# First layer of a two-layer block on Trainium2: part of the row fetches moved from GpSimd's indirect gathers to SyncE's DMAs at register positions

## The chip, the cores and the metric

One Trainium2 chip, one of its cores, one launch. The metric is the device time in microseconds (us). The kernel before took 780.52 us, the median of 3 runs from 779.7 to 783.94. Engines are named as in the profile: PE (TensorE's matmuls), PEld (its weight loads), DVE (VectorE), ACT (ScalarE), POOL (GpSimd) and SP (SyncE). SPq, POOLq and so on are the instructions that an engine's own sequencer carries out: register work, waits and DMA issues.

## The reference, cut to what matters

Input x has 16 batches of 256 positions with 256 features. The first layer adds to each row a product with one of up to 32 matrices, picked by the position alone (the same pick in every batch), and the layer after it is a mixture of 8 experts with one expert per row:

```
w = ctx[itok]                                 # one 256 x 256 matrix for each position s
x = x + einsum('bsd,sod->bso', layernorm(x), w)
x = x + experts(layernorm(x))                 # top-1 of 8, gelu, scaled by the gate
x = x + cross_attention(layernorm(x), ctx)
x = x + nvfp4_ffn(layernorm(x))
```

The change lies in the fetching of x's rows for the second line. All later parts are the same before and after.

## The kernel before, in words

**How the first layer is tiled.** Positions that share a matrix must meet in one matmul. DVE and PE sort the 256 positions by itok at run time and pad them, which gives 38 chunks (NCH) of 8 position slots (JS). A chunk has 128 rows: partition 16j + b holds batch b of the position in slot j. Four chunks make a group, so there are 10 groups (NG), of which the last has two chunks. The table idxu holds for each chunk one row number of x per partition: 256 b + position. idxf holds the same numbers as floats.

**Where rows come from.** POOL fetches chunk u of group g with one indirect DMA of 128 rows of 1 KB into xg[g % 4][:, u] (line 514). Four groups fit (NXG = 4). Groups 0 to 3 are fetched as soon as the table is ready. Group g + 4 is fetched when group g has been consumed: line 532 waits for the semaphore s_x1, which DVE raises twice a group (line 1617). Between two groups' fetches POOL also writes the rows of the group before out to the experts' lists in HBM, again with one indirect DMA per chunk (scatter, line 521). It can do so once DVE has computed the places (line 1661).

```
for g in range(NG):
    if g:
        scatter(g - 1)
    if g + NXG < NG:
        pool.wait_ge(s_x1, 2 * g + 2)
        gather(g + NXG)
scatter(NG - 1)
```

**Who uses them.** DVE runs the order written at lines 1666 to 1680. In stage g it adds the first half of group g (sums(g, 0), lines 1616 and 1617), takes the statistics of group g + 2 (stats1, lines 1597 to 1604, which wait for all of that group's fetches on s_gath), adds the second half of group g (sums(g, 1)), then takes statistics of the new rows (line 1624), the places of group g - 1 and the choice of expert for group g. ACT normalises the fetched rows (line 675), PE transposes them (line 1081) and multiplies them with the matrices (line 1093). xg is read for the last time in sums(g, 1).

**What SP does meanwhile.** SP issues its DMAs in program order. It waits for the first four groups' gathers (line 407), issues the loads of biases and attention weights (lines 408 to 419), then loads the 8 experts' weights, one expert (two DMAs of 512 KB, lines 392 and 393) after each of the first 8 groups is consumed:

```
sp.wait_ge(s_pe0, 7)
for e in range(E2):
    sp.wait_ge(s_x1, 2 * e + 2)
    load_expert(e)
```

The experts' weights are waited for by PE at line 1122 and by DVE at line 1725, after the first layer. Later SP reads row numbers from SBUF into registers with value_load and issues DMAs at them: lines 427 and 428 (zero rows), 431 and 436 (the first two expert tiles) and 440 and 441 (later tiles).

**The prologue.** DVE writes idxf and idxu (lines 1574 and 1575) and raises s_tab. PE works on the gate (lines 1060 and 1066), DVE copies its result (line 1589), then DVE waits in stats1(0).

Of the kernel before, what the change touches and what calls it, by code (L numbers as in the profile page):

```python
# [13 lines left out]
I32 = mybir.dt.int32  # L14
# [3 lines left out]
P = 128  # L18
# [44 lines left out]
def two_layers_kernel(nc, x, itok, ctxT, ctxO, mask, w_redT, wgT, W1, b1, W2, b2,  # L63
                      WqT, bq, WkT, bk, WvT, bv, bvc, WoT, bo, gate_w, up_w, down_w, s_in, s_in_down, out):
    NT, D = x.shape
    NB, S = ctxT.shape[1], ctxT.shape[3]
# [7 lines left out]
    JS = P // NB  # L74
# [4 lines left out]
    NG = -(-NCH // 4)  # L79
# [27 lines left out]
    with es:  # L107
        def sb(name, shape, dt=F32, stack=es):
            return stack.enter_context(nc.sbuf_tensor(name, shape, dt))

        def sem(name):
            return es.enter_context(nc.semaphore(name))

        def sem2(name):
            return [sem(f"{name}{h}") for h in range(2)]

        bank = [es.enter_context(nc.psum_tensor(f"bank{i}", [P, 512], F32)) for i in range(2)]
# [5 lines left out]
        ident = sb("ident", [P, P])  # L123
# [39 lines left out]
        ea = ExitStack()  # L163
# [23 lines left out]
        idxf = sb("idxf", [P, NIX], F32, ea)  # L187
# [10 lines left out]
        NXG = 4  # L198
# [3 lines left out]
        xg = [sb(f"xg{h}", [P, 4, D], F32, ea) for h in range(NXG)]  # L202
# [39 lines left out]
        sco = sb("sco", [P, 4, 4], F32, ea)  # L242
        niF = sb("niF", [P, 2, 4], F32, ea)
        niU = sb("niU", [P, 3, 4], U32, ea)
        oT = xts[:, 1].rearrange("p u c t -> p u (c t)")
        ea.close()

# [93 lines left out]
        s_v, s_p = sem("s_v"), sem("s_p")  # L341
        s_pe0, s_dv0, s_sq0 = sem("s_pe0"), sem("s_dv0"), sem("s_sq0")
        s_tab, s_ctn = sem("s_tab"), sem2("s_ctn")
        s_gath, s_scat = [[sem(f"{n}{k}") for k in range(m)] for n, m in (("s_gath", NXG), ("s_scat", 3))]

        s_st, s_sd = sem2("s_st"), sem2("s_sd")
# [36 lines left out]
        def count1(g):  # L383
            return min(4, NCH - 4 * g)

        block = es.enter_context(nc.Block())


        @block.sync
        def _(sp):  # L390
            def load_expert(e):
                sp.dma_start(W1s[:, bass.ds(e, 1)], W1[:, bass.ds(e, 1)]).then_inc(s_w, 16)
                sp.dma_start(W2s[:, bass.ds(e, 1)], W2[:, bass.ds(e, 1)]).then_inc(s_w, 16)
# [23 lines left out]
            sp.dma_start(boS[:], bo.partition_broadcast(P)).then_inc(s_cw, 16)  # L417
            sp.dma_start(bvcS[:], bvc).then_inc(s_cw, 16)
            sp.dma_start(maskS[:], mask).then_inc(s_cw, 16)
            sp.wait_ge(s_pe0, 7)  # L420
            for e in range(E2):
                sp.wait_ge(s_x1, 2 * e + 2)
                load_expert(e)

            sp.wait_ge(s_ziv, 1)
# [48 lines left out]
        def _(pool):  # L474
# [35 lines left out]
            def gather(g):  # L510

                pool.sem_inc(s_idle, 1)
                for u in range(count1(g)):
                    pool.indirect_dma_start(xg[g % NXG][:, u, :], None, x,  # L514
                                            bass.IndirectOffsetOnAxis(ap=idxu[:, 4 * g + u:4 * g + u + 1], axis=0)).then_inc(s_gath[g % NXG], 16)

# [9 lines left out]
            for g in range(NXG):  # L526
                gather(g)
# [6 lines that stand above are left out]
# [495 lines left out]
        def _(pe):  # L1029
# [6 lines left out]
            for c in range(2):  # L1036
                ins = pe.matmul(bank[1][0:E1, 0:1], ohs[:, c, :], ones[:, 0:1], start=c == 0, stop=c == 1)
# [8 lines left out]
            for c in range(DC):  # L1046
                ins = pe.matmul(bank[6][:, c * E2:(c + 1) * E2], wredT_s[:, c * P:(c + 1) * P], wgT_s[:], start=True, stop=True)
            ins.then_inc(s_pe0, 1)
            pe.wait_ge(s_dv0, 3)
            for c in range(2):  # L1050
                ins = pe.matmul(bank[3][:, 0:NIX], lmat[:, c, :], rmat[:, c, :], start=c == 0, stop=c == 1)
# [3 lines left out]
            for b in range(2):  # L1055
                pe.wait_ge(s_ctn[b], 32)
                for c in range(DC):
                    for j in range(4):
                        e = 8 * b + 2 * j
                        ins = pe.matmul(bank[4 + b][32 * j:32 * j + 32, :], gwp[:, c, :], ctxN[:, e:e + 2, c, :],  # L1060
                                        start=c == 0, stop=c == DC - 1)
                ins.then_inc(s_pe0, 1)
            for b in range(2):
                pe.wait_ge(s_get, b + 1)
                for n in range(4):
                    ins = pe.transpose(bank[6 + b][:, n * P:(n + 1) * P], gexT[:, b, n * P:(n + 1) * P], ident[:])
                ins.then_inc(s_pe0, 1)
# [143 lines left out]
            with pe.If(narrow == 1):  # L1211
# [127 lines left out]
                for c in range(DC):  # L1339
                    ins = pe.matmul(bank[7][:, 0:D], bvcS[:, c:c + 1].broadcast_to([P, P]), WoS[:, c, :], start=c == 0, stop=c == DC - 1)  # L1340
# [15 lines left out]
            with pe.Else():  # L1356
                with pe.Fori(0, NB) as b:
                    for q in range(2):
                        pe.wait_ge(s_cxn, b * 2 + (q + 1))
                        for c in range(DC):  # L1360
                            ins = pe.transpose(bank[0][:, c * S + q * P:c * S + (q + 1) * P], xn3[:, q, c * P:(c + 1) * P], ident[:])
                    ins.then_inc(s_ct, 1)
                    pe.wait_ge(s_cb, b + 1)
                    for n in range(DC):
                        for c in range(DC):
                            ins = pe.matmul(bank[1 + n][:, 0:S], WkS[:, c, n * P:(n + 1) * P], cb[:, c, :],
                                            start=c == 0, stop=c == DC - 1)
                        ins.then_inc(s_ck, 1)
                    for k in range(2):
                        for c in range(DC):  # L1370
                            ins = pe.matmul(bank[3 + k][:, 0:NH * VW], cb[:, c, k * P:(k + 1) * P], WvS[:, c, :],
                                            start=c == 0, stop=c == DC - 1)
                    ins.then_inc(s_cv, 1)
                    pe.wait_ge(s_cxt, b + 1)
                    for n in range(DC):
                        pe.wait_ge(s_cke, b * DC + (n + 1))
                        for c in range(DC):
                            ins = pe.matmul(bank[1 + n][:, 0:S], WqS[:, c, n * P:(n + 1) * P], xt3[:, c, :],
                                            start=c == 0, stop=c == DC - 1)
# [16 lines left out]
                    for j in range(2 * NC4):  # L1396
# [4 lines left out]
                        for m in range(4):  # L1401
                            for k in range(2):
                                n = 2 * m + k
                                ins = pe.transpose(bank[5 + n // 4][:, (n % 4) * P:(n % 4 + 1) * P],
                                                   sm[:, j % 2, m, k * P:(k + 1) * P], ident[:])
# [4 lines left out]
                        for m in range(4):  # L1410
                            hd = 4 * c + m
                            for k in range(2):
                                ins = pe.matmul(bank[7][:, hd * VW:(hd + 1) * VW], pt[:, 2 * m + k, :],
                                                V[:, k, hd * VW:(hd + 1) * VW], start=k == 0, stop=k == 1)
                        ins.then_inc(s_pv, 1)
                        if c == NC4 - 1:
                            pe.wait_ge(s_cn, b * 2 + (q + 1))
                            for k in range(DC):
                                ins = pe.transpose(bank[0][:, k * P:(k + 1) * P], ctxo[:, k * P:(k + 1) * P], ident[:])
                            ins.then_inc(s_cT, 1)  # L1420
                            pe.wait_ge(s_cTe, b * 2 + (q + 1))
                            for k in range(DC):
                                ins = pe.matmul(bank[1][:, 0:D], ctxoT[:, k, :], WoS[:, k, :], start=k == 0, stop=k == DC - 1)
# [85 lines left out]
        def _(v):  # L1509
# [7 lines left out]
            def bm(ap, n):  # L1517

                return ap.unsqueeze(1).broadcast_to([ap.shape[0], n, ap.shape[1]])
# [38 lines left out]
            for c in range(2):  # L1558
                ts(lmat[:, c, :], jslot[:].rearrange("p j b -> p (j b)"), pos1f[:, 2 + c:3 + c], sp1[:, c:c + 1],
                   ALU.is_equal, ALU.mult)  # L1560
                ins = ts(rmat[:, c, :], iota_c[:, 0:NIX], pos1f[:, c:c + 1], None, ALU.is_equal)
# [21 lines left out]
            v.tensor_copy(cnt[:], region[:])  # L1583
            for k in range(3):
                st.link(v.memset(row[k][:, :, C_ID:ROWW], 0.0))
            for b in range(2):
                v.wait_ge(s_pe0, b + 8)
                for q in range(2):
                    ins = v.tensor_copy(ctxs[:, 8 * b + q:8 * b + q + 7:2, :, S + E2:CW],
                                        bank[6 + b][:, 2 * q * P:(2 * q + 2) * P]  # L1590
                                        .rearrange("p (c j e) -> p j c e", c=DC, e=32)[..., 0:E2])
# [2 lines left out]

            def stats1(g):

                v.wait_ge(s_gath[g % NXG], 64 * (g // NXG) + 16 * count1(g))
                for u in range(count1(g)):
                    ins = v.bn_stats(bst[:, 0, u, :], xg[g % NXG][:, u, :])
                st.link(ins)  # L1600
                v.sem_inc(s_idle, 1)
                for u in range(count1(g)):
                    ins = v.bn_aggr(mv[:, g % 3, u, :], bst[:, 0, u, :])
                ins.then_inc(s_st[0], 1)
# [58 lines left out]
            for g in range(2):  # L1663
                stats1(g)
                inverses(g)
            for g in range(NG):
                if g >= 3:
                    v.wait_ge(s_scat[g % 3], 64 * (g // 3))
                sums(g, 0)
                if g + 2 < NG:  # L1670
                    stats1(g + 2)
                    inverses(g + 2)
                if count1(g) > 2:
                    sums(g, 1)
                if g == NG - 1:
                    places(g - 1)
                row_stats(g)
                if 0 < g < NG - 1:
                    places(g - 1)
                choice(g)  # L1680
# [318 lines left out]
            with v.If(narrow == 1):  # L1999
# [83 lines left out]
                b = NB - 1  # L2083
# [23 lines left out]
            with v.Else():  # L2107
# [3 lines left out]
                with v.Fori(0, NB) as b:  # L2111
# [8 lines left out]
                    for k in range(2):  # L2120
                        ins = tt(V[:, k, :], bank[3 + k][:, 0:NH * VW], bvS[:], ALU.add)
                    ins.then_inc(s_cve, 1)
                    for j in range(2 * NC4):
# [4 lines left out]
                        for k in range(2):  # L2128
                            ins = tt(sm[:, j % 2, 2 * k:2 * k + 2, :], bank[3 + k][:].rearrange("p (m s) -> p m s", m=2),
                                     bm(maskS[:, q, :], 2), ALU.add)  # L2130
# [21 lines left out]
                for t in range(1, NTILE + 1):  # L2152
                    ins = v.bn_stats(st2[:, t, :], X2[:, t, 0:D])
# [75 lines left out]
            g = NTILE // 4 - 1  # L2229
# [82 lines left out]
```

## Time and profile before

| what | value |
|---|---|
| median of 3 runs | 780.52 us |
| the profiled execution's own time | 781.68 us |
| its span, first to last instruction | 780.0 us |
| mean granted clock of TensorE | 0.906 of full speed |
| busy in the span: PE, DVE, ACT, POOL | 80%, 78%, 52%, 27% |
| the first layer's group stages | about 31 to 130 us of the span |

A busy share is an average over all stages of the kernel. Only the first 145 us of the span contain the code that the change touches. SP has no busy share on the page, as all that it does is sequencer work; its instructions are found by line and in the timeline of its queue. A DMA's duration on a queue is the time that the sequencer spends on it; the time to landing is told apart from it.

### The profile page before, as it was taken

What the parts mean: (1) busy time and instruction counts of PE and PEld (TensorE: products, weight loads), DVE (VectorE), ACT (ScalarE), POOL (GpSimd) and SP (SyncE); (2) the same over time, 40 slices, a digit from 0 to 9 for tenths busy, and PEclk for the clock granted to TensorE, in tenths of its full rate; (3) what the DMA queues carried; (4) which work ended last, traced back from release to release, by engine and by line L of the source; (5) the groups of instructions that cost most, each with busy time, mean ns of one, the idle gap of its engine ahead of it and who ended that gap; (6) DMA issues with size and microseconds to landing.
All of it is one profiled execution on the core that took longest, in us unless ns stands there. A gap on an engine that the chain in (4) does not pass through costs nothing.

```text
span 780.0 us, 14048 instructions
## 1 busy us (share of the span) xinstructions
PE 625.2 (80%) x3935; PEld 457.8 (59%) x3944; DVE 606.9 (78%) x1551; ACT 408.5 (52%) x709; POOL 209.6 (27%) x255
## 2 busy tenths in 40 slices
PE   5499885399999999788999999998436766676665
PEld 3287663266777666567888888887212443334333
DVE  7278888666677666667888988887468989989995
ACT  1334330133232233266657666656777779867672
POOL 5617765344455554200112322211000000000000
PEclk9699998599999999898999999999767777977998
DMA  8795553631221110240000000000000000000001
GB/s 321 226 351 178 194 205 123 173 159 52 65 70 54 54 59 33 62 161 1 1 0 0 0 0 0 0 1 1 5 0 0 14 23 17 28 13 27 13 27 55
DMA packets 30958, 53.99 MB, mean 69 GB/s; under 512 B 4973, under 2 KB 23806, under 8 KB 29760
## 3 DMA queue, kind: packets, MB, share of 16 engines
q1 hardware_dynamic: 24480, 39.02, 15.0%
q0 software_dynamic: 5568, 13.61, 5.0%
q10 hardware_dynamic: 864, 0.82, 0.4%
q8 instruction: 20, 0.33, 0.2%
q14 instruction: 26, 0.21, 0.1%
HBM read 39.38 MB, written 15.93 MB: 71 GB/s over the span
## 4 chain that ended last, share of the span: by engine, by line
PE 44%; DVE 27%; ACT 14%; issue 9%; DMA 3%; POOL 2%; DVEq 1%; ACTq 0%; SPq 0%; POOLq 0%
PE quad L1144 8%; PE bank L1161 5%; PE bank L1281 5%; PE quad L1093 3%; PE quad L1265 3%; PE bank L1296 3%; PE bank L1478 2%; PE quad L1446 2%; ACT ctxs L976 2%; DMA xg<-in_x,idxu 2%; PE quad L1455 2%; ACT hqT L993 2%; PE quad L1256 2%; PE quad L1152 2%; DVE nS L2010 2%
## 5 line engine op out<-in xcount | busy, mean ns | idle before, releaser
L1144 PE MATMUL quad<-W1s,xts 128*128 x160 | 75.0, 607 | 2.2 <-DVE hid L1777 2.1
L1161 PE MATMUL bank<-W2s,hidT 128*128 x320 | 72.5, 379 | 0.3 <-ACT hidT L724 0.3
L1478 PE MATMUL bank<-dT,hqT 128*128 128x256 bf16 x256 | 50.5, 370 | 27.5 <-ACT hqT L993 27.5
L602 POOL TENSOR_TENSOR X<-fo,X 128x256 f32<-128x256 f32 (+1 forms) x32 | 21.9, 684 | 185.7 <-DVE fo L2032 185.7
L1161 PEld LDWEIGHTS bank<-W2s,hidT 128*128 128x128 f32 x320 | 60.0, 190 | 12.6 <-issue 5.3
L720 ACT ACTIVATE hid<-hid 128x512 f32<-128x512 f32 x40 | 25.3, 633 | 76.7 <-DVE hid L1777 76.7
L1281 PE MATMUL bank<-nVB,nPT 128*128 128x34 f32 x512 | 63.0, 279 | 0.0
L1281 PEld LDWEIGHTS bank<-nVB,nPT 128*128 128x128 f32 x512 | 59.6, 191 | 3.7
L555 POOL DMA_INDIRECT x_after_ffn<-row,niU x40 | 39.4, 985 | 72.6 <-DVE row L1789 54.0
L2180 DVE SCALAR_TENSOR_TENSOR hh<-quad,gmx,sil 128x512 f32<-128x512 f32 x64 | 45.2, 744 | 15.5 <-PE quad L1455 7.5
L1478 PEld LDWEIGHTS bank<-dT,hqT 128*128 128x128 bf16 x256 | 32.3, 133 | 38.9 <-ACT hqT L993 29.4
L1777 DVE TENSOR_TENSOR hid<-quad,b1s 128x512 f32<-128x512 f32 x40 | 27.7, 691 | 33.6 <-PE quad L1144 29.1
L823 ACT COPY nPT<-quad 128x1024 f32<-128x1024 f32 x32 | 32.5, 1015 | 37.0 <-PE quad L1265 33.8
L1144 PEld LDWEIGHTS quad<-W1s,xts 128*128 128x128 f32 x160 | 29.5, 193 | 35.0 <-issue 34.3
L964 ACT ACTIVATE sil<-quad,gmx 128x512 f32<-128x512 f32 x64 | 40.9, 690 | 13.0 <-PE quad L1446 11.0
L1093 PE MATMUL quad<-ctxs,hid 128*128 x160 | 41.9, 417 | 4.5 <-DVE lgt L1617 1.9
L1455 PE MATMUL quad<-uT,xqT 128*128 128x512 bf16 x128 | 38.3, 406 | 8.7 <-DVE hh L2180 8.0
L2010 DVE TENSOR_TENSOR nS<-quad,maskS 128x1024 f32<-128x1024 f32 x32 | 39.0, 1218 | 7.9 <-PE quad L1256 7.9
L521 POOL DMA_INDIRECT rows_by_expert<-row,pi x38 | 37.9, 996 | 27.0 <-DVE pi L1661 16.7
L514 POOL DMA_INDIRECT xg<-in_x,idxu x38 | 37.2, 978 | 28.8 <-DVE lgt L1617 10.7
L1446 PE MATMUL quad<-gT,xqT 128*128 128x512 bf16 x120 | 34.6, 408 | 12.3 <-ACT xqT L956 11.2
L2018 DVE TENSOR_TENSOR nS<-nS,nM 128x512 f32<-128x512 f32 x64 | 41.4, 687 | 1.1
(325 smaller groups left out, 1492.3 us busy)
## 6 DMA issues: line engine op xcount, KB each, us to landing
row<-rows_by_expert SPq DMA_DIRECT2D x38, 134.0 KB, 2.1
W1s<-in_ctxO SPq DMA_DIRECT2D x4, 1024.0 KB, 7.8
ctxs<-in_ctxT SPq DMA_DIRECT2D x4, 1024.0 KB, 13.4
W1s<-in_W SPq DMA_DIRECT2D x8, 512.0 KB
W2s<-in_W SPq DMA_DIRECT2D x8, 512.0 KB
out<-yo SPq DMA_DIRECT2D x16, 256.0 KB, 2.2
X<-x_after_ffn SPq DMA_DIRECT2D x7, 516.0 KB, 7.2
b1s<-in_b SPq DMA_DIRECT2D x1, 2048.0 KB
```

The source lines that it names most:

```text
L555: pool.indirect_dma_start(x2_d, bass.IndirectOffsetOnAxis(ap=niU[:, h, u:u + 1], axis=0), row[h][:, u, 0:XW], None, bounds_check=NT - 1, o ...
L964: act.activation(sil[:, u % 2, k * 512:(k + 1) * 512], bank[2 + k][:], ACT.Silu, scale=gmx[:, 8:9]).then_inc(s_sil, 1)
L1093: ins = pe.matmul(quad[:, u, 0:CW], xz[g % 2][:, u, z, c, :], ctxs[:, bass.ds(ex, 1), c, :].rearrange("p o s -> p (o s)"), start=z + c == ...
L1144: ins = pe.matmul(bank[2 + u % 2][:], xt[:, u, c, :], W1s[:, bass.ds(ex, 1), c, :].rearrange("p o s -> p (o s)"), start=c == 0, stop=c == ...
L1161: ins = pe.matmul(bank[6 + u % 2][:, 0:D], hidT[:, u % 2, c, :], W2s[:, bass.ds(ex, 1), c, :].rearrange("p o s -> p (o s)"), start=c == 0, ...
L1281: ins = pe.matmul(bank[7][:, n * 2 * VW:(n + 1) * 2 * VW], nPT[q][:, k, c * P:(c + 1) * P], nVB[h][:, n, :], start=True, stop=True)
L1446: ins = pe.matmul(bank[2 + k][:], xqT[:, u, c, :], gT[:, c, k * 512:(k + 1) * 512], start=c == 0, stop=c == DC - 1)
L1455: ins = pe.matmul(bank[4 + k][:], xqT[:, u, c, :], uT[:, c, k * 512:(k + 1) * 512], start=c == 0, stop=c == DC - 1)
L1478: ins = pe.matmul(bank[(1, 7)[u // 2]][:, (u % 2) * D:(u % 2 + 1) * D], hqT[:, u % 2, c, :], dT[:, c, :], start=c == 0, stop=c == FT - 1)
L2010: tt(nS[q][:].rearrange("p (k m) s -> p k m s", k=4), scored.rearrange("p k (m s) -> p k m s", m=4), maskS[:, q, S - KW:S].unsqueeze(1).un ...
L2018: tt(half, half, bc(nM[q][:, HG * k:HG * k + HG], KW), ALU.subtract).then_inc(n_sub, 1)
L2180: v.scalar_tensor_tensor(hh[u // 2][:, o:o + 512], bank[4 + k][:], gmx[:, 11:12], sil[:, u % 2, k * 512:(k + 1) * 512], ALU.mult, ALU.mult ...
```

## The change

Groups 4 to 8 each have four chunks. Of these, POOL now gathers chunks 0 and 1, and SP fetches chunks 2 and 3. The first four groups and the last group (two chunks) stay with POOL. So 10 chunks (the list SYNC) move. For each of them SP reads the 8 positions of the chunk's slots from a new tile, slot, into registers, with bounds 0 and 255, and issues 8 DMAs: one for each slot, 16 rows of 1 KB, the same position in all 16 batches, to 16 partitions. SP does this for group e + 4 before it loads expert e, behind the wait on s_x1 that was there. slot is made in the prologue: PE picks each chunk's positions for batch 0 out of idxf by one small matmul per chunk with columns of the identity, and DVE copies all 80 numbers as integers. stats1 waits for both kinds of fetch. In POOL's loop nothing else changes.

```
+        def by_pool(g):
+            return 2 if NXG <= g < NG else count1(g)
+        def by_sync(g):
+            return count1(g) - by_pool(g)
+        SYNC = [(g, u) for g in range(NG) for u in range(by_pool(g), count1(g))]
...
+            x3 = x.rearrange("(b s) d -> b s d", s=S)
+            def gather(g, u):
+                n = SYNC.index((g, u)) * JS
+                _, at = nc.values_load_multi_w_load_instructions(slot[0:1, n:n + JS], engines=[mybir.EngineType.SP],
+                                                                 min_val=0, max_val=S - 1)
+                for j in range(JS):
+                    sp.dma_start(xg[g % NXG][NB * j:NB * j + NB, u, :],
+                                 x3[:, bass.ds(at[j], 1), :].rearrange("b o d -> b (o d)")).then_inc(s_gsp[g % NXG], 16)
             sp.wait_ge(s_pe0, 7)
+            sp.wait_ge(s_slot, 1)
             for e in range(E2):
                 sp.wait_ge(s_x1, 2 * e + 2)
+                if e + NXG < NG:
+                    for u in range(by_pool(e + NXG), count1(e + NXG)):
+                        gather(e + NXG, u)
                 load_expert(e)
...
-                for u in range(count1(g)):
+                for u in range(by_pool(g)):
                     pool.indirect_dma_start(xg[g % NXG][:, u, :], None, x,
...
+            pe.wait_ge(s_tab, 1)
+            for n, (g, u) in enumerate(SYNC):
+                ins = pe.matmul(bank[1][0:1, P + n * JS:P + (n + 1) * JS], idxf[:, 4 * g + u:4 * g + u + 1], ident[:, 0:P:NB],
+                                start=True, stop=True)
+            ins.then_inc(s_slt, 1)
             for b in range(2):
                 pe.wait_ge(s_get, b + 1)
...
+            v.wait_ge(s_slt, 1)
+            v.tensor_copy(slot[:, 0:JS * len(SYNC)], bank[1][0:1, P:P + JS * len(SYNC)]).then_inc(s_slot, 1)
             for b in range(2):
                 v.wait_ge(s_pe0, b + 8)
...
-                v.wait_ge(s_gath[g % NXG], 64 * (g // NXG) + 16 * count1(g))
+                v.wait_ge(s_gath[g % NXG], 16 * sum(by_pool(k) for k in range(g % NXG, g + 1, NXG)))
+                if by_sync(g):
+                    v.wait_ge(s_gsp[g % NXG], 16 * JS * sum(by_sync(k) for k in range(g % NXG, g + 1, NXG)))
```

## Rows read from the trace of the kernel before

**Rows 1.** POOL's timeline: first writes of groups 1 and 2 (start, length, instruction, idle before).

```profile
70.03 1.02 POOL L521 DMA_INDIRECT rows_by_expert<-row,pi  x1 [0.30 <-issue]
...
80.34 1.02 POOL L521 DMA_INDIRECT rows_by_expert<-row,pi  x1 [0.30 <-issue]
```

**Rows 2.** DVE's waits, 44 to 146 us: total, times, longest, all in us.

```profile
DVE bst L1599 <- DMA xg<-in_x,idxu: 1.5, 3, 0.8
```

**Rows 3.** Stretches from one consumed group to the next: length, busy times, clock, DMA.

```profile
55.31:65.20 9.89, 9.89 (x60) 8.05 (x59) 8.52 (x48) 3.88 (x11) 4.27 (x5) 1.00 0.57 210
...
85.67:96.37 10.70, 9.59 (x57) 7.20 (x57) 8.53 (x49) 3.76 (x11) 8.26 (x9) 1.00 0.60 202
96.37:106.40 10.03, 8.62 (x52) 6.00 (x51) 8.66 (x48) 3.75 (x11) 7.59 (x9) 1.00 0.56 198
```

**Rows 4.** DVE's timeline: the statistics of groups 4, 5 and 8 begin.

```profile
61.80 0.42 DVE L1599 BATCH_NORM_STATS2 bst<-xg 128x6 f32<-128x256 f32 x1
...
71.97 0.43 DVE L1599 BATCH_NORM_STATS2 bst<-xg 128x6 f32<-128x256 f32 x1 [0.30 <-DMA xg<-in_x,idxu]
...
103.01 0.42 DVE L1599 BATCH_NORM_STATS2 bst<-xg 128x6 f32<-128x256 f32 x1
```

**Rows 5.** SP's register loads and DMAs by source line: ns min/median/max, starts in us.

```profile
L440 SPq TENSOR_LOAD <-b_row x36: 263/268/282, 144.3 to 280.6; - x36
L440 SPq SEQ_ASSERT  x36: 18/18/24, 144.8 to 281.1; - x36
...
L441 SPq MOVE row<-rows_by_expert x36: 29/29/38, 144.9 to 281.3; - x36
L441 SPq DMA_DIRECT2D row<-rows_by_expert x36: 332/338/347, 145.0 to 281.3; - x36
...
DMA to landing us min/median/max: 2.0/2.1/2.6
...
L431 SPq TENSOR_LOAD <-b_row x2: 263/338/412, 141.4 to 142.1; - x2
L431 SPq FUSED_REGOPS  x2: 152/152/152, 141.8 to 142.7; - x2
```

**Rows 6.** SP's timeline: a run of four load-and-DMA steps, and a DMA pair without loads.

```profile
143.30 0.92 SPq L436 DMA_DIRECT2D row<-rows_by_expert  x2
144.97 3.60 SPq L441 DMA_DIRECT2D row<-rows_by_expert  x4
```

**Rows 7.** SP's queue in its timeline: one load each of experts 0, 1 and 7.

```profile
46.60 0.35 SPq L392 DMA_DIRECT2D W1s<-in_W  x1
...
55.68 0.45 SPq L393 DMA_DIRECT2D W2s<-in_W  x1
...
115.46 0.33 SPq L392 DMA_DIRECT2D W1s<-in_W  x1
```

**Rows 8.** By source line: a DMA of 16 rows of 1 KB on SP, and the shortest register step.

```profile
L396 SPq DMA_DIRECT2D wredT_s<-in_w_redT x1: 419/419/419, 1.3 to 1.3; - x1
...
L440 SPq FUSED_REGOPS  x60: 51/152/165, 144.6 to 280.9; - x60
```

**Rows 9.** Prologue, by source line and in the timeline: small matmuls, DVE's copies and first statistics.

```profile
L1037 PEld LDWEIGHTS bank<-ones,ohs x4: 102/104/114, 5.8 to 5.9; 128*16 128x16 f32 x4
...
21.99 0.35 DVE L1589 COPY ctxs<-bank 128x64 f32<-128x64 f32 x2 [0.37 <-PE bank L1066]
...
26.67 1.40 DVE L1599 BATCH_NORM_STATS2 bst<-xg 128x6 f32<-128x256 f32 x4 [4.32 <-DMA xg<-in_x,idxu]
```

**Rows 10.** PE's timeline after an idle stretch, and stretches around the layer's end.

```profile
34.66 6.49 PE L1093 MATMUL quad<-ctxs,hid 128*128 x16 [1.69 <-ACT hid L662]
...
41.86 3.83 PE L1093 MATMUL quad<-ctxs,hid 128*128 x16
...
126.00:130.00 4.00, 1.41 (x18) 0.81 (x17) 3.42 (x25) 0.00 (x0) 2.16 (x3) 1.00 0.09 34
130.00:134.00 4.00, 0.14 (x5) 0.14 (x5) 3.03 (x20) 0.30 (x1) 3.08 (x4) 0.75 0.31 110
```

More of the change, by code:

```diff
@@ L244, in two_layers_kernel @@
         niU = sb("niU", [P, 3, 4], U32, ea)
+        slot = sb("slot", [1, JS * 2 * (NG - NXG)], I32, ea)
         oT = xts[:, 1].rearrange("p u c t -> p u (c t)")
@@ L343, in two_layers_kernel @@
         s_tab, s_ctn = sem("s_tab"), sem2("s_ctn")
+        s_slt, s_slot = sem("s_slt"), sem("s_slot")
+        s_gsp = [sem(f"s_gsp{k}") for k in range(NXG)]
         s_gath, s_scat = [[sem(f"{n}{k}") for k in range(m)] for n, m in (("s_gath", NXG), ("s_scat", 3))]
```

## The prediction

> **What bounds the kernel now.** The stretch that the change touches is read in four views. First POOL's timeline: from 60 to 108 us POOL never rests longer than 0.3 us. A group costs it four writes and four gathers, and from one group's first write to the next group's, 10.31 us pass [rows 1], 1.29 us for each indirect DMA. That looks like the bound. The second view says how much of one: of DVE's waits in this stretch, those for fetched rows are 1.5 us in all, three times, at most 0.8 us [rows 2]. Third, the stretches between consumed groups: the one that waits for no fetch is 9.89 us long, the worst that waits 10.70, and 96.37 to 106.40, again without such a wait, 10.03 [rows 3]. DVE is busy for 8.5 us in each, and what is left there are its own short steps back to back, so POOL's 10.3 us lie only 0.4 us above what DVE's chain needs. Fourth, DVE's timeline gives the moments at which the rows of groups 4, 5 and 8 are wanted: 61.80, 71.97 and 103.01 us; only the middle one of these had to wait (0.30) [rows 4].
>
> So fetches that came for nothing would win 1.5 us, 0.2% of 780. Anything within 0.5% (3.9 us) either way is about what a measurement of this kernel can't tell from no change. The question is then whether SP can deliver its half in time.
>
> **The change, part by part.**
>
> *POOL* loses 10 gathers, 10 x 1.29 = 12.9 us of its time. Its group falls to 6 x 1.29 = 7.7 us, below the 9.89 of the stage, and the 1.5 us of waits are all that this can bring.
>
> *SP* gains, per group, two chunks: each one read of 8 registers, 8 bounds checks and 8 DMAs. Rows show this work later in the kernel, one value at a time. A read from SBUF takes 268 ns (up to 412), a check's register step 152 ns and its assertion 18 ns, the move 29 ns, the DMA 338 ns [rows 5]. A run of four such steps takes 3.60 us from the first DMA's start to the last one's end [rows 6], so (3.60 - 0.34)/3 = 1.09 us a step. The five durations make 0.81 us; the 0.28 left are a short address step and six gaps, so about 0.04 each. That splits the 1.09 into 0.31 for the read with its gap, 0.25 for the check (0.152 + 0.018 + 2 x 0.04) and 0.53 for the DMA with address and move. Two DMAs without a read between them stand 0.92 - 0.36 = 0.56 us apart [rows 6], which fits.
>
> For a chunk I take one read for all 8 values (the call asks for the whole slice) at the longest time seen for one, 0.41 + 0.04 = 0.45 us; 8 checks, 2.00 us; 8 DMAs, 4.24 us: 6.69 us. A group is two chunks, 13.38 us. The expert's load behind it takes 0.35 + 0.45 and a gap [rows 7], 0.86 us with the wait. **SP's period is then 14.24 us a group, where the stage needs 9.89.**
>
> Start: SP is ready at 46.6 us, when group 0 has been consumed [rows 7]. Five groups of gathers and four expert loads lie before the end of the last gather: 46.60 + 5 x 13.38 + 4 x 0.86 = 116.9 us; the last DMA begins 0.34 earlier and lands 2.1 us after its begin [rows 5], at 118.7. Group 4 lands at 46.60 + 13.38 + 1.76 = 61.7, just as it is wanted (61.80); group 5 at 76.0 in place of 71.97; from there every group comes 14.2 us after the last. SP never waits for s_x1 any more, as it runs behind the consumers. Statistics of group 8, which began at 103.01, begin at 118.7: **15.7 us later**. Everything after that point hangs on it: stages 6 to 9, the last places, the writes to the lists, the second layer. I let the rest follow unchanged, so the sum is +15.7 us.
>
> A rule of the Trainium skill speaks against my read price: in "DMA: Bandwidth & Descriptors", Latency and other measured facts, a register load from memory has a floor of about 600 ns. An estimate by that page puts 0.6 + 0.04 for the read of each of the 10 chunks, 1.9 us more in all. The trace has 263 to 412 ns, so the sum stays as it is.
>
> *What the trace doesn't show.* (a) A read of 8 values: from 0.31 us (as one value) to 8 x 0.31 = 2.48 us (8 reads); nearest is a single instruction, hence 0.45. (b) A check: at the shortest register step, 51 ns [rows 8], it would be 0.15 us, 80 x 0.10 = 8.0 us less in all; a check that costs nothing is a rival below. (c) A DMA of 16 rows: the one of this size in the prologue took 419 ns [rows 8], 80 x 0.08 = 6.5 us more. I keep 338, as that one has a register address.
>
> *Expert loads* come behind the gathers: expert 0's DMAs go out at about 60 instead of 46.6 us, expert 7's at its own group's time, 115.5 + 15.7 [rows 7]. They are awaited only after the layer, more than 25 us later, so they cost nothing; expert 4's goes out at 117. If that cover went, PE would wait for the last MB before its first expert tile. The gathers share their queue with these loads, but each group's last DMA goes out 13 us behind the load ahead of it, so it isn't held up.
>
> *Prologue.* 10 matmuls with a one-column weight, 20 passes; the nearest row is 104 ns a pass [rows 9], 2.1 us on PE ahead of the gate's transposes. DVE copies their result in some 0.25 us and finished its last prologue copy at 22.34; it then idles 4.32 us for the first rows until 26.67 [rows 9]. So 2.1 + 0.25 are covered; from nothing to 0.5 us if a pass takes twice as long. A gain is excluded: nothing is taken away there. SP's new wait on slot is met 20 us before it.
>
> *PE's clock.* With 14.24 us a stage, of which it is busy for 9.59 [rows 3], PE idles some 4.7 us in each. Behind the prologue's idle stretch 16 passes ran in 6.49 us, later on in 3.83; but the stretch 126 to 130, with PE busy 1.41 of 4.00 us, still had the full clock (2.4 GHz), and only the next one fell to 0.75 [rows 10]. So I take nothing, and keep 6.49 - 3.83 = 2.7 us, paid once at the layer's end, as the upper bound.
>
> **How this stands to the runs.** The sum is made against the profiled execution, 781.68 us, which gives 797.4. That execution lies 1.16 us above the median of 780.52, so the predicted median is 780.52 + 15.7 = **796.2 us**.
>
> **Rivals.**
>
> *A, the forecast: SP's sequencer becomes the bound.* Chance 0.68. Its own range is 786 to 806: low with cheap checks (-8.0) and a read of 0.31 us (-1.4), high with 419 ns a DMA (+6.5) and the cold PE (+2.7).
>
> *B, SP keeps up.* SP must finish the five groups before DVE wants group 8, which without fetch waits is at 101.5 us: 5 G <= 101.5 - 1.76 - 46.60 - 3.44, so G <= 9.95 us, 0.62 us for each DMA with its share of read and check. That decides. If the checks vanish or are hidden, G is 2 x (0.45 + 4.24) = 9.4 us, SP keeps up and the 1.5 us of waits go: 779.0 us. For it: the DMA path alone, 0.53, fits. Against it: the checks' 152 ns stand beside every value loaded. A rule of the Trainium skill points this way ("DMA: Bandwidth & Descriptors", Issuing engines are not separate DMA queues): issuing from several engines only saves sequencer time, which is usually small beside the transfer. By that rule the issue time is no bound and B's time comes out. The trace disagrees in this place: 0.53 us of issuing for 16 KB, beside 2.1 us to landing that overlap. Chance 0.15, of which 0.12 within 0.5% and 0.03 for a gain over 3.9 us that no row shows.
>
> *C, 8 separate reads a chunk.* Each DMA costs the 1.09 us of the run [rows 6], G = 17.4, the last landing is at 46.60 + 87.2 + 3.44 + 1.76 = 139.0 and the time 780.52 + 36.0 = 816.5. For it: every read in this trace has one value. Against: the call takes a slice. Chance 0.12.
>
> The remaining 0.05 is for worse: reads apart and longer DMAs together, or instruction fetch stalls in SP's new straight-line code.
>
> **The numbers.** The range takes in A and C: 786 to 817, leaving out B and the worst. Faster 0.03, same 0.12, slower 0.85 (A, C and the remainder).
>
> **What would show it.** In the changed kernel's profile, SP's queue should have runs of 8 DMAs about 0.53 us apart, 13.4 us from a group's first read to its last DMA, with no wait for s_x1 after the first group; DVE's first statistics of a group should wait about 4 us for SP's DMAs in each of stages 3 to 6, stretches of 14.2 us in place of 9.9 to 10.7; POOL should idle some 6 us a group. Group 8's statistics should begin near 118.7 us and the stages behind it keep their lengths. The prediction is wrong if SP still waits for s_x1 between groups (B), if it shows several reads a chunk (C), or if the time comes back or grows after the layer.

## The result and the profile after

The changed kernel takes 802.41 us (median of 10 runs, 799.67 to 807.4), the kernel before 780.77 beside it (10 runs). The ratio is 1.028, 95% interval 1.0249 to 1.0311: 21.6 us slower, where the forecast was 15.7 slower, 796.2 in a range of 786 to 817. The profiled execution took 800.6 us.

The page of the changed kernel: span, and the chain that ended last by engine and by line. SP's queue had 0% of the chain before.

```profile
span 798.9 us, 14494 instructions
...
PE 42%; DVE 23%; ACT 14%; issue 10%; SPq 6%; DMA 3%; POOL 1%; DVEq 1%; ACTq 0%; POOLq 0%
```

Its stretches from one consumed group to the next, with the columns of [rows 3]. What was 9.9 to 10.7 us is 14.5, with DVE's 8.5 us of work unchanged in it. POOL has 6.0 us of work in the last two, where it had 7.6 to 8.3, and the clock there falls below 1.00.

```profile
64.60:79.10 14.50, 11.65 (x62) 7.92 (x60) 8.34 (x47) 3.56 (x10) 7.56 (x8) 1.00 0.52 160
79.10:93.60 14.50, 11.70 (x54) 9.04 (x54) 8.56 (x48) 3.66 (x11) 5.97 (x6) 0.76 0.45 137
93.60:108.10 14.50, 10.94 (x54) 8.19 (x54) 8.44 (x48) 3.74 (x10) 5.96 (x6) 0.88 0.44 140
```

DVE's timeline and, in the second fence, the waits of DVE, SP and POOL in the layer (total, times, longest). The statistics of groups 5 to 8 each wait 4 to 5 us for SP's DMAs, and those of group 8 begin at 120.19, not 103.01 [rows 4]. SP waits for a consumed group only twice, for the loads of the last two experts: it runs behind its consumers. POOL, which from 60 to 108 us never rested longer than 0.3 us, now waits 48.4 us for places in the layer, where it waited 16.7 us before.

```profile
77.03 1.40 DVE L1634 BATCH_NORM_STATS2 bst<-xg 128x6 f32<-128x256 f32 x4 [5.04 <-DMA xg<-in_x]
...
91.62 1.41 DVE L1634 BATCH_NORM_STATS2 bst<-xg 128x6 f32<-128x256 f32 x4 [4.65 <-DMA xg<-in_x]
...
106.31 1.40 DVE L1634 BATCH_NORM_STATS2 bst<-xg 128x6 f32<-128x256 f32 x4 [4.72 <-DMA xg<-in_x]
...
120.19 1.41 DVE L1634 BATCH_NORM_STATS2 bst<-xg 128x6 f32<-128x256 f32 x4 [3.96 <-DMA xg<-in_x]
```

```profile
DVE bst L1634 <- DMA xg<-in_x: 19.2, 5, 5.0
...
SPq L403 <- DVE lgt L1652: 10.0, 2, 8.3
...
POOL rows_by_expert L547 <- DVE pi L1696: 48.4, 8, 10.2
```

SP's new instructions by source line (ns min/median/max) answer to [rows 5]: one read per chunk, one check per value, one DMA per slot.

```profile
L436 SPq FUSED_REGOPS  x80: 147/147/177, 46.8 to 114.5; - x80
L436 SPq SEQ_ASSERT  x80: 18/18/33, 47.0 to 114.7; - x80
L436 SPq TENSOR_LOAD <-slot x10: 522/526/731, 46.0 to 112.2; - x10
...
L439 SPq DMA_DIRECT2D xg<-in_x x80: 315/316/1029, 49.0 to 118.4; - x80
```

The chain in order of time shows where a chunk's 6.6 us go (start, length, what). The read begins at 105.57, the first check at 106.13 and the next at 106.39, so about 0.25 us a check; the first DMA comes at 108.30, and those of the end of the run stand 0.50 us apart. The next chunk's read begins at 112.19.

```profile
105.57 0.53 SPq L436
106.13 0.15 SPq L436
...
106.39 0.15 SPq L436
...
108.30 0.35 SPq L439
...
111.34 0.32 SPq L439
...
111.83 0.32 SPq L439
...
112.19 0.52 SPq L436
...
118.42 1.68 DMA xg<-in_x
```

### The profile page after: what moved, and what is told of

It is laid out like the page before. It is cut to its first block, busy times and chain, and to the rows that moved or that the text cites. A ratio compares the mean times of both kernels' runs of the same rounds, so it can differ in the third digit from the quotient of the medians.

```text
span 798.9 us, 14494 instructions
## 1 busy us (share of the span) xinstructions
PE 634.6 (79%) x3955; PEld 463.5 (58%) x3964; DVE 606.6 (76%) x1552; ACT 407.9 (51%) x709; POOL 200.1 (25%) x245
## 3 DMA queue, kind: packets, MB, share of 16 engines
q1 hardware_dynamic: 27040, 40.33, 15.3%
## 4 chain that ended last, share of the span: by engine, by line
PE 42%; DVE 23%; ACT 14%; issue 10%; SPq 6%; DMA 3%; POOL 1%; DVEq 1%; ACTq 0%; POOLq 0%
PE quad L1175 7%; PE bank L1192 5%; PE bank L1312 5%; SPq L439 3%; PE quad L1124 3%; PE quad L1296 3%; PE bank L1327 3%; PE bank L1509 2%; PE quad L1477 2%; ACT ctxs L1002 2%; PE quad L1486 2%; ACT hqT L1019 2%; SPq L436 2%; PE quad L1287 2%; PE quad L1183 2%
## 5 line engine op out<-in xcount | busy, mean ns | idle before, releaser
L547 POOL DMA_INDIRECT rows_by_expert<-row,pi x38 | 37.8, 995 | 57.6 <-DVE pi L1696 48.4
L1124 PE MATMUL quad<-ctxs,hid 128*128 x160 | 44.2, 433 | 3.3 <-issue 2.4
L1019 ACT COPY hqT<-bank 128x1024 bf16<-128x1024 bf16 x32 | 31.7, 1021 | 19.9 <-PE bank L1498 19.9
```

The costliest lines, as they stand in the source:

```text
L1019: act.copy(hqT[:, u % 2].rearrange("p c t -> p (c t)"), bank[(6, 0, 6, 6)[u]][:].bitcast(BF16)).then_inc(s_hTe, 1)
L1124: ins = pe.matmul(quad[:, u, 0:CW], xz[g % 2][:, u, z, c, :], ctxs[:, bass.ds(ex, 1), c, :].rearrange("p o s -> p (o s)"), start=z + c == ...
```

## The experiments

Three theories were put to the test. **Issue**: SP's sequencer sets the pace with its reads, checks and DMA issues, 6.6 to 7.4 us a chunk in the profile after. **Transfer**: SP's small DMAs land late, on a queue that they share with the experts' loads. **Prologue**: the slot table, or other new instructions, cost the time. Kernels that ran together share their runs of the kernel before. The groups' statistics are read from DVE's timeline in each run's profile.

**One chunk a group on SP.**

```
         def by_pool(g):
-            return 2 if NXG <= g < NG else count1(g)
+            return 3 if NXG <= g < NG - 1 else count1(g)
```

> SP fetches one of the four chunks of groups 4 to 8 in place of two. Issue theory (SP's sequencer sets the pace): a chunk took SP 7.05 us in the changed kernel, so with the expert load its period is 8.0 us, below the 9.9 us of a stage, and POOL's is 7 x 1.29 = 9.0: nobody waits for SP, the time is that of the kernel before less at most 1.5 us, 779 to 781. Transfer theory (SP's small DMAs land late behind the expert loads on their queue): half as many DMAs, but the first of them still stand behind a load, so some 8 us of the 21.6 stay, about 789. Prologue theory (the slot table or other new instructions cost it): unchanged near 802.

782.57 us, before 781.22; ratio 1.001 (0.9981 to 1.0039). The 21.6 us are gone with half of the fetches, not half of the time: a threshold, as issuing has and a price for each fetch hasn't. But the gain isn't there either. DVE waits 2.0 us, once, now for POOL's rows. In POOL's and DVE's timelines of that run group 8's last gather is issued at 96.56 and its statistics begin at 102.74:

```profile
92.70 0.99 POOL L547 DMA_INDIRECT rows_by_expert<-row,pi  x1 [0.30 <-issue]
...
96.56 0.95 POOL L540 DMA_INDIRECT xg<-in_x,idxu  x1 [0.30 <-issue]
...
102.74 1.41 DVE L1634 BATCH_NORM_STATS2 bst<-xg 128x6 f32<-128x256 f32 x4 [1.98 <-DMA xg<-in_x,idxu]
```

The gather was issued late although POOL had time to spare, as the writes of the group before stand ahead of it and they wait for places. From its issue to DVE's go 6.2 us passed, just behind two experts' loads that SP issued at 92.5 and 94.2. Whether the loads slowed it no run separates; with the order exchanged (the last experiments) the same loads cost no wait.

**Two chunks without bounds checks.**

```
                 _, at = nc.values_load_multi_w_load_instructions(slot[0:1, n:n + JS], engines=[mybir.EngineType.SP],
-                                                                 min_val=0, max_val=S - 1)
+                                                                 min_val=0, max_val=S - 1,
+                                                                 skip_runtime_bounds_check_because="slots hold positions below S")
```

> The changed kernel without the bounds checks of the 80 positions; the DMAs, their bytes and their order are the same. Issue theory: each value loses a register step of 0.147, an assertion of 0.018 and two gaps, 0.255 us, so a group falls from 14.1 to 10.0 us and SP's period to 11.0; group 8 lands at about 101.7 us where it is wanted at 101.5 to 103, so 779 to 783 in place of 802.4. Transfer theory: unchanged, 800 to 804. Prologue theory: unchanged.

783.75 us, before 781.22; ratio 1.0035 (1.0004 to 1.0066). All but 2.5 of the 21.6 us vanish, with the same 80 DMAs, bytes and queue: the transfer and the prologue theory both fall. Group 8's statistics begin at 101.89. SP's DMA issues were unchanged, 316 ns each; with the checks away it delivers every 10 to 12 us, just in time: two waits for its rows, 2.0 us in all.

**Three chunks a group on SP.**

```
-            return 2 if NXG <= g < NG else count1(g)
+            return 1 if NXG <= g < NG - 1 else count1(g)
...
-        slot = sb("slot", [1, JS * 2 * (NG - NXG)], I32, ea)
+        slot = sb("slot", [1, JS * 3 * (NG - NXG)], I32, ea)
```

> SP fetches three of the four chunks of groups 4 to 8. Issue theory: a group is 3 x 7.05 = 21.1 us and the period 22.1, the last landing is at 46.0 + 5 x 21.1 + 4 x 0.95 + 1.7 = 157 us in place of 120, statistics of group 8 begin 54 us later than in the kernel before, so about 835. Transfer theory: the time grows with the bytes on SP's queue, by half of 21.6, about 813. Prologue theory: 803.

833.9 us, before 781.22; ratio 1.0683 (1.0639 to 1.0726), as the issue theory said and 20 us from the next. Group 8's statistics begin at 155.17, 34.98 later than with two chunks: 7.0 us for each of the five added chunks. DVE's waits:

```profile
DVE bst L1634 <- DMA xg<-in_x: 53.7, 5, 12.1
```

**The prologue alone.** All gathers stay with POOL; the list SYNC, written out, still makes the slot table.

```
         def by_pool(g):
-            return 2 if NXG <= g < NG else count1(g)
+            return count1(g)
...
+        SYNC = [(g, u) for g in range(NXG, NG - 1) for u in (2, 3)]
```

> The slot table is made and SP waits for it as in the changed kernel, but all gathers stay with POOL. Issue theory and transfer theory: 780 to 781.5, as the kernel before. Prologue theory: about 800.

784.0 us, before 781.22; ratio 1.0031 (1.0003 to 1.0058). It isn't the 21.6 us, but it is 2.8 us above the kernel before, more than expected. Its profile shows no such cost in the layer: group 0's statistics begin at 25.86 (26.67 before), group 8's at 102.18 (103.01). The next experiment has nearly the same prologue (6 of the 10 small matmuls) and a ratio of 0.9997, so this stays open.

**Two chunks, but of every second group.**

```
-            return 2 if NXG <= g < NG else count1(g)
+            return 2 if g in (4, 6, 8) else count1(g)
```

> SP fetches two chunks of groups 4, 6 and 8 only; POOL gathers groups 5 and 7 whole. Issue theory: SP has two stages, about 20 us, for its 14.1 us and a load or two; each group lands within about 1 us of when it is wanted, so 780 to 783. Transfer theory or a fixed price of each fetch by SP: three fifths of 21.6, about 794.

782.1 us, before 782.04; ratio 0.9997 (0.9975 to 1.0019). Sixty per cent of the fetches cost nothing that shows in the time once SP has two stages for each group; group 4's statistics still wait 2.3 us.

**Two chunks of groups 4 and 5 only.**

```
-            return 2 if NXG <= g < NG else count1(g)
+            return 2 if g in (4, 5) else count1(g)
```

> SP fetches two chunks of groups 4 and 5 only. Issue theory: group 4 lands as it is wanted (under 1 us late), group 5 at about 76 us, 4 to 5 us late, and the debt is paid once: 784 to 787. A price per fetch: two fifths of 21.6, about 789.5.

787.58 us, before 782.04; ratio 1.0061 (1.0032 to 1.009): 5.5 us, 0.6 above the upper end. Group 4's statistics begin at 62.85, 1.05 late, and group 5's, after a wait of 6.3 us, at 79.07, where 76 was expected. Single DMAs took SP up to 1.75 us there (316 ns at the median). The longest began at 72.29, ten microseconds after the last expert's load had been issued (62.17); what it stands on is said with the terms of SP's period below.

**The experts' loads issued by ACT.**

```
                     for u in range(by_pool(e + NXG), count1(e + NXG)):
                         gather(e + NXG, u)
-                load_expert(e)
...
                 deviations(g, 1)
+                if g < E2:
+                    if g == 0:
+                        act.wait_ge(s_pe0, 7)
+                    act.wait_ge(s_x1, 2 * g + 2)
+                    act.dma_start(W1s[:, bass.ds(g, 1)], W1[:, bass.ds(g, 1)]).then_inc(s_w, 16)
+                    act.dma_start(W2s[:, bass.ds(g, 1)], W2[:, bass.ds(g, 1)]).then_inc(s_w, 16)
```

> As the changed kernel, but ACT issues the experts' loads (on its own queue, after the deviations of the group's rows), so that SP's queue holds fetches alone. Issue theory: SP saves 4 x 0.95 = 3.8 us before the last fetch, 798 to 799. Transfer theory: the fetches no longer stand behind 1 MB loads on the queue, so most of the 21.6 goes, 785 or less.

800.12 us, before 782.04; ratio 1.0212 (1.0176 to 1.0248), so near 2% that the verdict is unclear between slower and the same. The time is 1.1 us above the expected 798 to 799. The changed kernel ran beside it at 804.29, so the loads' removal gives 4.2 us, where 3.8 were expected. Sharing the queue with 1 MB loads isn't the cause. In SP's timeline of this run the 80 DMAs stand in one unbroken line, 65.5 us long from the first DMA on; the reads of successive groups stand 13.6 to 14.0 us apart:

```profile
49.76 65.49 SPq L439 DMA_DIRECT2D xg<-in_x  x80
```

**The changed kernel again.**

> The changed kernel a second time, to see what varies between executions: the first profile accounts for 17.2 us at group 8's statistics and 18.9 us in the span, while the medians differ by 21.6. Issue theory: group 8's statistics again at 119 to 121 us and a time of 800 to 805; if the 2.7 us between come from the fetches, a slower execution has them later than 121 us, otherwise its later stages are longer.

804.29 us, before 782.04; ratio 1.0277 (1.0236 to 1.0319). This profiled execution took 804.12. Group 8's statistics begin at 122.54, 2.35 us later than in the first profile. That is past the 121 us which had been named as the mark of a delay made by the fetches. SP's last DMA is issued 0.65 us later, and from its issue to DVE's go it takes 1.7 us longer:

```profile
119.07 3.37 DMA xg<-in_x
```

So 17.2 and 19.5 us of the loss lie before group 8's statistics in the two profiles. From the first tile of the experts' stage to the end of the span it is 633.5 us in the kernel before (780.0 - 146.5), 635.2 and 635.9 in the two profiles of the changed one, 633.6 with three chunks and 635.9 with the prologue alone. Over all the profiles of this case that part lies between 631.4 us (groups 4 and 5 only) and 637.9 (loads by ACT, the one kernel that issues the experts' weights otherwise). It varies by up to 5 us between executions of kernels that are the same there, and one profile can't tell whether any of it belongs to the change.

**POOL's order: gathers first.** One chunk on SP won nothing, since POOL's gathers stood behind its writes. Three runs exchange the two, in the kernel before, with one chunk on SP, and with two chunks without checks:

```
             for g in range(NG):
-                if g:
-                    scatter(g - 1)
                 if g + NXG < NG:
                     pool.wait_ge(s_x1, 2 * g + 2)
                     gather(g + NXG)
+                if g:
+                    scatter(g - 1)
```

> The kernel before, with one exchange in POOL's loop: a group's gathers are issued ahead of the writes of the group before. If the 1.5 us of waits for fetched rows come from the writes that stand ahead of the gathers, they go: statistics of group 8 at about 101.5 us and 779 to 780, which the comparison cannot tell from 781. If POOL's rate (10.3 us a group) is what delays them, the waits stay at 1 to 1.5 us and move to the writes' readers.

> The exchange of the run before together with one chunk by SP. Issue theory: no wait for rows anywhere, stages of 9.85 us, statistics of group 8 at 100.7 us, 778.5 to 780.5; it would be the fastest version, by 0.2% at most. In the run with one chunk alone the last fetch landed 2.0 us late behind two expert loads; if the loads' traffic sets that and not POOL's order, 1 to 2 us of wait remain here too.

> The exchange with two chunks by SP and without bounds checks. SP's period without checks was 10.5 to 11.3 us with the load, still above the stage's 9.85, so SP's lateness of up to 1.2 us stays: statistics of group 8 at 101.5 to 102 us, 780 to 783. If POOL's order was what delayed that run, 100.7 us and 779.

In the kernel before, the exchange gives 780.35 us, before 781.76; ratio 0.9983 (0.9968 to 0.9998). DVE no longer waits for fetched rows, and group 8's statistics begin at 101.19. From group 3's statistics to group 8's it is 49.55 us, 51.09 in the kernel before. That is the 1.5 us of [rows 2], without moving a fetch. With one chunk on SP as well: 780.87, ratio 0.9981 (0.9961 to 1.0002), no wait for rows, group 8 at 100.22 (DVE's timeline):

```profile
100.22 0.74 DVE L1634 BATCH_NORM_STATS2 bst<-xg 128x6 f32<-128x256 f32 x2
```

With two chunks and no checks: 783.13, ratio 1.0012 (0.9992 to 1.0033); DVE waits 3.1 us in all for SP's rows, group 8 comes at 104.71, 2.7 us above the expected 102. There SP's pace still decides.

## Why the prediction was right, and where it was off

**The bound.** POOL's 10.3 us a group lie hardly above DVE's chain, so little could be won, and SP's sequencer becomes the bound: both hold. Half of the fetches, sixty per cent of them at half the pace, or all of them without checks bring the time back to within 0.4% of before; half as many again cost 34.98 us more at group 8. Late fetches, the sign, and the place (groups 5 to 8, 4 to 5 us each) came out as forecast.

**The terms of SP's period.** The check, 0.25, was right. The read of 8 values was mis-sized: 0.526 us and a gap in place of 0.45. That is far below 8 reads, but more than any single read of SP's in the trace before, of which the longest is 471 ns (line 427) and not the 412 that I took for it. The Trainium skill's floor of about 600 ns ("DMA: Bandwidth & Descriptors", Latency and other measured facts) is nearer to the read of 8 than the value I took. As a floor it doesn't hold in these traces, where a single read takes 263 ns at the least [rows 5] and 8 values take 522. The DMA is 0.50 in place of 0.53. The load pair behind a group takes 0.95 (104.62 to 105.57), not 0.86. In an undisturbed chunk these cancel: 6.62 us against 6.69.

What was missing is disturbance. Single DMAs take up to 1.03 us in the first two groups, and SP stops for some 0.4 us between two steps of the checks in three of the groups. So the reads of successive groups stand 15.2, 15.3, 14.6 and 14.5 us apart, not 14.24, 2.6 us more in all. SP began 0.55 us earlier than forecast (46.05) and the end was 0.5 us shorter, which leaves group 8 1.5 us later (120.19, not 118.7). The part from the last issue to DVE's go alone moves by 1.7 us between executions.

The traces show what the long DMAs stand on. The profile lists loads of instructions as a queue of their own (first row, the page: 20 of them, 0.33 MB in the whole span). In the changed kernel's profile one of 16 KB is under way from 71.09 to 72.03; the DMA that SP begins at 71.35 ends at 72.38 (second row, the chain). Ten profiles have fetches on SP. After 52 us of the span 18 of these fetch DMAs take more than 0.7 us, and all 18 overlap such a load and end 0.35 to 0.41 us after it. Beside 13 of them no packet of 2 KB or more moves on SP's queue, so the experts' loads aren't what they have in common. The longest of the run with groups 4 and 5 only is one of them (72.29 to 74.04, the load until 73.68). The prediction named stalls of instruction fetch, but only in its remainder for worse and not in the sum. Whose instructions these loads bring, and why SP waits for them, no run shows.

```profile
q8 instruction: 20, 0.33, 0.2%
...
71.35 1.03 SPq L439
```

**The size.** Of 21.6 us the forecast had 15.7. The first profile has 17.2 at group 8, the second 19.5. The terms mis-sized are SP's time for its groups, up to 15.3 us where 14.24 was taken, and in the second profile the time from the last issue's start to DVE's go, 3.4 us where 2.1 was taken; I had taken both undisturbed. Some 2 us more came after the layer in both profiles. I had let that part follow unchanged, and whether it does stays open: the prologue alone measured 0.31% above the kernel before, another kernel with nearly the same prologue 0.03% below.

**The prologue** was priced too high but rightly at nothing: the 20 passes took 0.65 us, not 2.1 (first row below, PE's timeline), and group 0's statistics began no later.

**PE's clock** missed in one point. With 3.57 us of idling in a stage it did fall, in that stretch to 0.76 on the mean. The 8 passes behind the idling took 2.10 us at a granted clock of 0.50, the lower of the two levels (second row); 8 such passes took 1.04 us in the kernel before (at 76.67). The stages didn't get longer by it: less DVE's waits for SP's rows, the three stretches above are 9.5 to 9.9 us. Nor did it cost anything where I had feared it, at the layer's end: from group 8's statistics to the last full sums 19.08 us pass (120.19 to 139.27), as in the kernel before (103.01 to 122.09).

```profile
19.45 0.65 PE L1091 MATMUL bank<-ident,idxf 128*1 128x8 f32 x20
...
80.88 2.10 PE L1112 MATMUL bank<-ident,xn 128*128 128x128 f32 x8 [3.57 <-ACT xn L701]
```

**Rival B's price** was wrong in a step that didn't decide. It said that the waits go as soon as SP keeps up. With one chunk SP kept up, yet DVE waited 2.0 us: over these five groups it was not POOL's rate that held the gathers back but its order. The Trainium skill's rule set beside B ("DMA: Bandwidth & Descriptors", Issuing engines are not separate DMA queues) says that initiating a DMA usually takes little of a sequencer's time beside the DMA itself. Here it doesn't hold: 0.50 us of issuing and 0.25 of check stand beside 1.7 us from the last issue to DVE's go, and the time went into the checks and issues, not into the queue shared with the loads. **Rival C** (a read for each value) is excluded by the 10 reads.

## What to carry to other kernels

Price an indirect DMA's replacement by its instructions on the new queue: 128 rows in one 1.29 us slot of POOL became 8 DMAs, 8 checks and a read, 6.6 us of SP, and a second engine with spare time is no relief unless its period fits under the stage's. Before moving work off a queue that looks full, ask whether its order, not its rate, makes the consumer wait; exchanging two lines took away the 1.5 us of waits that the move could have won at most. At 0.9983 (0.9968 to 0.9998) the time shows little of it.

## What the runs showed of the hardware that was not expected

- A DMA's issue time on SP doesn't follow its size: 316 ns for 16 rows of 1 KB, 338 for 128 rows [rows 5], 419 for 16 rows in the prologue [rows 8].
- A read of 8 registers in one instruction takes 526 ns, a single one 268 [rows 5]. An estimate from these two is about 37 ns for each further value.
- The bounds check of a loaded value costs 0.25 us of SP, half as much as the DMA that uses it.
- A small DMA that mostly issues in 316 ns takes SP up to 2.09 us (two chunks without checks, gathers first, at 71.35) when a 16 KB load of instructions is under way: 18 of 18 such DMAs above 0.7 us. Some near 50 us take up to 1.30 us without one; there the loads of biases and weights are still moving on SP's queue, and nothing shows more than that both happen at once.
- The time from the last issue's start to DVE's go was 1.7 us in one execution of the changed kernel and 3.4 in another. What made the difference stays open.
